# Attention on 32-row and 32-column parts of TensorE, and expert offsets loaded by the pair

**Profile.** The page is one execution under the profiler, slowest core; times in us unless marked ns, Lnnn a source line. Parts: engine busy times, 40 slices in busy tenths (PEclk is TensorE's granted clock), DMA queues, the critical chain, the costliest instruction groups (busy, mean ns, idle before and its releaser), DMA issues.

```text
span 1094.1 us, 22297 instructions
## 1 busy us (share of the span) xinstructions
PE 872.6 (80%) x7596; PEld 651.9 (60%) x7597; DVE 726.8 (66%) x1559; ACT 471.7 (43%) x748; POOL 506.3 (46%) x483
## 2 busy tenths in 40 slices
PE   4267376788888888225899979898999899999995
PEld 3224265676667776112576756665776656678884
DVE  6995878655555555657847585766766476857774
ACT  4667734455555554521433334342444523223332
POOL 4858345455675552677536261634121233115631
PEclk9578569999999999755998897897999988999998
DMA  6264324475455567645112020212000001012310
GB/s 252 67 198 138 93 80 122 131 234 158 136 173 166 153 149 125 210 140 166 39 49 64 25 78 10 77 34 62 2 11 11 20 21 59 32 47 83 93 49 20
DMA packets 52400, 103.33 MB, mean 94 GB/s; under 512 B 8624, under 2 KB 31152, under 8 KB 52208
## 3 DMA queue, kind: packets, MB, share of 16 engines
q1 hardware_dynamic: 35920, 57.62, 16.1%
q0 software_dynamic: 16416, 44.85, 15.8%
HBM read 70.72 MB, written 29.62 MB: 92 GB/s over the span
## 4 chain that ended last, share of the span: by engine, by line
PE 51%; DVE 21%; POOL 11%; issue 10%; ACT 4%; DMA 2%; DVEq 0%; SPq 0%; POOLq 0%; ACTq 0%
PE ps L1898 13%; PE ps L1899 12%; PE ps L1900 12%; POOL HT L644 8%; DVE X L1596 3%; DVE act_s L1461 2%; PE ps L2211 2%; PE ps L2208 2%; PE ps L2049 2%; DVE nm L1537 1%; PE ps L2158 1%; PE ps L2155 1%; PE ps L2024 1%; DVE stats L1082 1%; PE ps L2178 1%
## 5 line engine op out<-in xcount | busy, mean ns | idle before, releaser
L631 POOL DMA_INDIRECT HT<-h_rows,decs x160 | 155.9, 974 | 136.2 <-PE ps L2024 74.8
L644 POOL DMA_INDIRECT HT<-y_rows,slot_of x128 | 134.2, 1049 | 73.1 <-issue 36.0
L996 ACT ACTIVATE TM<-ps 128x768 f32<-128x768 f32 x64 | 51.9, 811 | 169.2 <-PE ps L2188 169.1
L1898 PE MATMUL ps<-big,stage 128*128 x320 | 88.4, 276 | 0.3 <-ACT stage L906 0.3
L1899 PE MATMUL ps<-big,stage 128*128 x320 | 88.4, 276 | 0.0
L1537 DVE TENSOR_REDUCE nm<-ps 128x4 f32<-128x768 f32 x64 | 61.0, 953 | 40.9 <-PE ps L2158 40.7
L1900 PE MATMUL ps<-big,stage 128*128 x320 | 87.8, 274 | 0.0
L906 ACT ACTIVATE stage<-ps 128x1024 f16<-128x1024 f16 x80 | 80.8, 1011 | 13.4 <-PE ps L2024 12.7
L1596 DVE SCALAR_TENSOR_TENSOR X<-HT,weight_of,X 128x256 f32 (+1 forms) x128 | 65.5, 512 | 24.7 <-DMA HT<-y_rows,slot_of 15.5
L1461 DVE COPY act_s<-ps 128x512 f16<-128x512 f16 x80 | 33.9, 424 | 67.2 <-PE ps L2049 66.4
L1898 PE MATMUL ps<-big,H_hi 128*128 (+1 forms) x272 | 74.8, 275 | 3.4 <-DVE H_lo L1728 1.9
(11 more groups left out here) (393 smaller groups left out, 2784.0 us busy)
## 6 DMA issues: line engine op xcount, KB each, us to landing
y_rows<-HT SPq DMA_DIRECT2D x80, 256.0 KB
ew_raw<-in_wexp SPq DMA_DIRECT2D x14, 384.0 KB, 3.5
qa<-in_wexp SPq DMA_DIRECT2D x13, 384.0 KB, 3.4
TM<-in_wrest SPq DMA_DIRECT2D x9, 480.0 KB, 4.1
pc_raw<-in_wexp SPq DMA_DIRECT2D x7, 384.0 KB, 3.6
HT<-h_rows,decs POOLq DMA_INDIRECT x160
ew_raw<-in_wrest SPq DMA_DIRECT2D x5, 480.0 KB, 4.3
TM<-in_ctx SPq DMA_DIRECT2D x4, 512.0 KB, 8.4
```

The source lines that it names most:

```text
L631: nc.gpsimd.indirect_dma_start(out=G[:, s % BODY, 2 * D * j:2 * D * j + 2 * D], out_offset=None, in_=h_rows, in_offset=bass.IndirectOffset ...
L644: nc.gpsimd.indirect_dma_start(out=Z[:, (g // 2) * TOP_K + k, :], out_offset=None, in_=y_rows, in_offset=bass.IndirectOffsetOnAxis(ap=slot ...
L1898: nc.tensor.matmul(o, a_hi, b_hi, start=start, stop=False, **kw)
```

**Old kernel.**

| what | before |
|---|---|
| median of 3 runs | 1097.54 us |
| the profiled execution's own time | 1095.78 us |
| its span in the trace | 1094.1 us |
| TensorE matmuls, busy | 872.6 us (80%) |
| VectorE, busy | 726.8 us (66%) |
| ScalarE, busy | 471.7 us (43%) |
| GpSimd, busy | 506.3 us (46%) |

**Reference program.**

```python
h = hidden_states.reshape(-1, Hd)
g = silu(einsum('th,eih->tei', h, w_gate))
u = einsum('th,eih->tei', h, w_up)
routed = einsum('tei,ehi->th', g * u * combine[:, :, None], w_down)
...
q, k, v = heads(query @ Wq.T + bq), heads(key @ Wk.T + bk), heads(value @ Wv.T + bv)
scores = einsum('bhqd,bhkd->bhqk', q, k) / sqrt(D_HEAD)
local = abs(idx[:, None] - idx[None, :]) <= WINDOW // 2       # WINDOW = 128
scores = where(local[None, None, :, :], scores, -inf)
attn = softmax(scores, axis=-1)
ctx = einsum('bhqk,bhkd->bhqd', attn, v)
return ctx.transpose(0, 2, 1, 3).reshape(B, S, D_MODEL) @ Wo.T + bo
```

**Modification.** Scores: the queries are no longer copied by DMA into four buffers that hold one part of 32 rows each and zeros elsewhere; the matmuls read 32 rows of queries, keys, selector and maxima, and the two heads of a step alternate. Values: the values are the stationary operand, 32 columns for each head (16 high, 16 low), and the probabilities stream; four heads write four parts of 32 rows of one bank, and ones in place of values give the sums in another bank. The context comes out with features on the partitions, so the transposes of it go, while the output projection has four groups of 128 rows instead of two, its weight rows being repeated. The context is divided by a reciprocal of 512 elements a lane instead of 16.

Experts: the products of gate and up of a pair come ahead of the down products of an earlier pair, on TensorE and VectorE, and two offsets are loaded for each pair instead of twelve for each body. Some steps change engines or places: the rows of the queries and the high part of the values move to ScalarE, and the rows of six batches (two before) for the feed-forward layer are normalised and turned during the last two batches of attention.

```diff
 def tile_body(i):
-    at = offsets(3 * BODY)
     for q in range(BODY):
         s = i * BODY + q
         tile_turn(s, q)
+        if later(i) or q >= 1:
+            tile_gate_up(s - 1, (q - 1) % BODY, offsets((q - 1) % BODY))
         if later(i) or q >= 3:
-            tile_down(s - 3, (q - 3) % BODY, at[2 * q:2 * q + 2])
-        if later(i) or q >= 1:
-            tile_gate_up(s - 1, (q - 1) % BODY, at[2 * q + 4:2 * q + 6])
-        if q == BODY - 1:
-            load_offsets(i + 1)
+            tile_down(s - 3, (q - 3) % BODY, offsets((q - 3) % BODY))
+        load_offsets((q + 1) % BODY, 2 * BODY * i + 2 * q + EPAD + 2)
         if later(i) or q >= 2:
             tile_turn_hidden(s - 2, (q - 2) % BODY)
...
 # score_columns, after the mask matmuls of both heads
-for kt in range(2):
-    o = ps[:, bank, kt * SPAN:kt * SPAN + SPAN]
-    q = by_group(alone[j])[:, g, kt * WINDOW:kt * WINDOW + SPAN]
-    keys = slice(kt * P, kt * P + P)
-    nc.tensor.matmul(o, headsel[:, at_h, :], nmT[:, kt * WINDOW:kt * WINDOW + SPAN], ...)
-    nc.tensor.matmul(o, by_group(kh[par])[:, g, keys], q, ...)
-    last = nc.tensor.matmul(o, by_group(kl[par])[:, g, keys], q, ...)
+for kt in range(2):
+    at = slice(kt * WINDOW, kt * WINDOW + SPAN)
+    keys = slice(kt * P, kt * P + P)
+    q = by_group(qs[par])[:, g, at]
+    for k, (a, m) in enumerate(((nm_sel[:, g, :], nmT[:, at]), (by_group(kh[par])[:, g, keys], q),
+                                (by_group(kl[par])[:, g, keys], q))):
+        for jj in range(2):
+            sl = slice(32 * (2 * jp + jj), 32 * (2 * jp + jj) + 32)
+            last = nc.tensor.matmul(ps[:, jj, kt * SPAN:kt * SPAN + SPAN], a[sl], m[sl], ...)
...
-def values(b, par, n):
...
-                for first, p in ((True, P_hi), (False, P_lo)):
-                    nc.tensor.matmul(ps[:, bank, w], p[:, n % 4, jj, q_full], v[full], ...)
-                for end, p in ((False, P_hi), (True, P_lo)):
-                    last = nc.tensor.matmul(ps[rows_part, bank, w], p[:, n % 4, jj, q_part], v[part], ...)
+def values(b, par, g):
+    pe.wait_ge(p_split, 8 * b + 2 * g + 2)
...
+    for kt in range(2):
+        at = slice((g % 2) * 2 * P + kt * WINDOW, (g % 2) * 2 * P + kt * WINDOW + SPAN)
+        for first, part in ((True, P_hi), (False, P_lo)):
+            for bank in (6, 7):
+                for j in range(4):
+                    p = part[:, (2 * g + j // 2) % 4, j % 2, kt * SPAN:kt * SPAN + SPAN]
+                    v = V2[par][:, kt * HEADS + 4 * g + j, :] if bank == 6 else ones32
+                    last = nc.tensor.matmul(ps[32 * j:32 * j + 32, bank, at], v, p, ...)
...
 def half_context(b, half):
-    dve.wait_ge(av_done, 8 * b + 4 * half + 4)
-    for qt in range(2):
-        last = nc.vector.tensor_reduce(avs[:, qt, :, :], ps[:, 6 + qt, 0:8 * 2 * HV]..., AX.X, ALU.add)
...
-    step.inc(nc.vector.reciprocal(rc[:, :, :], avs[:, :, :, DH]))
-    step.wait()
-    for qt in range(2):
-        last = nc.vector.tensor_tensor(cx[:, qt, ...], avs[:, qt, :, 0:DH], rc..., ALU.mult)
-    last.then_inc(cx_ready, 1)
+    dve.wait_ge(av_done, GRP * b + 2 * half + 2)
...
+    step.inc(nc.vector.reciprocal(rB, ps[:, 7, :]))
+    step.wait()
+    nc.vector.tensor_tensor(cx[half], ps[:, 6, :], rB, ALU.mult).then_inc(cx_ready, 1)
...
 # TensorE's attend(b, par)
-        if n == 1 and later(b):
-            turn_context(b - 1)
-        if n == 3 and later(b):
+        if n == 4 and later(b):
             project_out(b - 1)
-        if 3 <= n < 7:
-            values(b, par, n - 3)
+        if n in (3, 5, 7):
+            values(b, par, (n - 3) // 2)
+        k = at_step(EARLY_TURN, b, n)
+        if k is not None:
...
+            turn(turns[2], k, at, EARLY_BANK[k], t)
...
-    values(b, par, 4)
     if within(b + 2):
         project_queries(b + 2, par)
-    values(b, par, 5)
     turn_maxima(b + 1)
     project_keys(b + 2)
-    values(b, par, 6)
     project_values(b + 2)
-    values(b, par, 7)
+    values(b, par, 3)
```

More of the change, by code:

```diff
@@ L557, in head_selector @@
             def head_selector():
-                step.inc(nc.gpsimd.memset(headsel[:, :, :], 0.0))
+                step.inc(nc.gpsimd.memset(nm_sel, 0.0))
                 step.wait()
[L561 to L564, removed]
-                    step.wait()
-                for t in alone[:3]:
-                    step.inc(nc.gpsimd.memset(t, 0.0))
+                for row in range(0, P, GRP):
+                    if row % 32 < 2 * GRP:
+                        step.inc(nc.gpsimd.affine_select(out=nm_sel, in_=nm_sel, pattern=[[-1, GRP], [0, P]], base=-row,
+                                                         channel_multiplier=1, compare_op=ALU.not_equal, fill=1.0))
+                        step.wait()
             def rows_lo(n):
@@ L675, in attend @@
                     inverse_root(7 + b, 2 * b + 4, 2 * b + 6)
+                if b == B - 2:
+                    inverse_root(5 + B, 0, FIRST_TILES)
+                if b == B - 1:
+                    inverse_root(6 + B, FIRST_TILES, FFN_EARLY)
                 add_bias(b)
-                if b + 1 == B:
-                    inverse_root(5 + B, 0, FFN_EARLY)
+                if b >= B - 2:
+                    for n in range(3):
+                        rows2_lo(3 * (b - B + 2) + n)
                 if b + 2 < B:
@@ L736, in add_bias2 @@
                     .then_inc(bias2_added, 1)
[L738 to L745, removed]
+            routing_constants()
+            for c in range(NC - 1):
+                add_bias2(c)
+            inverse_root(7 + B, FFN_EARLY, NT)
+            rows2_lo(B - 2)
+            rows2_lo(B - 1)
+            add_bias2(NC - 1)
             def fetch_rows(s):
@@ L971, in key, with context_hi, values_hi, query_rows @@
                 nc.scalar.activation(kh[par], tk, ACT.Copy).then_inc(kh_done, 1)
[L973 to L976, removed]
+            def context_hi(b, half):
+                act.wait_ge(cx_ready, 2 * b + half + 1)
+                since(act, o_done, b)
+                nc.scalar.activation(cT_hi[:, 2 * half:2 * half + 2, :], cx[half].rearrange("p (g n) -> p g n", g=2),
+                                     ACT.Copy).then_inc(c_hi_done, 1)
+            def values_hi(b, par):
+                act.wait_ge(v_out, b + 1)
+                since(act, av_done, GRP * b - GRP)
+                nc.scalar.activation(V2[par][:, :, 0:DH], vt.rearrange("p (n d) -> p n d", d=DH), ACT.Copy)\
+                    .then_inc(v_hi_done, 1)
+            def query_rows(b):
+                act.wait_ge(shift_ready, b + 3)
+                since(act, turns[1].turned, b)
+                for h in range(2):
+                    c = ds(2 * b + h, 1)
+                    last = nc.scalar.activation(rows_st[:, h, :], one(X[:, c, :]), ACT.Identity, bias=shift[:, c],
+                                                scale=rstd[:, c])
+                last.then_inc(turns[1].rows_ready, 1)
             def rows2_hi(n):
                 act.wait_ge(turns[2].rows_ready, n + 1)
-                at = stage_at(n)
-                nc.scalar.activation(H2[:, n, :, 0:D], stage[:, 2 * at:2 * at + 2, :], ACT.Copy)\
+                t, at = rows_home(n)
+                nc.scalar.activation(H2[:, n, :, 0:D], t[:, 2 * at:2 * at + 2, :], ACT.Copy)\
                     .then_inc(r2_hi_done, 1)
@@ L986, in probabilities_hi @@
                 act.wait_ge(exp_done, 8 * b + n + 1)
-                since(act, av_done, 8 * b + n - 3)
+                since(act, av_done, GRP * b + (n - 4) // 2 + 1)
                 nc.scalar.activation(P_hi[:, n % 4, :, :], PT[:, n % 4, :, :], ACT.Copy).then_inc(p_hi_done, 1)
@@ L998, in attend @@
                         probabilities_hi(b, n - 1)
[L999 to L1003, removed]
+                    if n == 1 and later(b):
+                        context_hi(b - 1, 1)
+                    if n == 5 and within(b + 2):
+                        query_rows(b + 2)
+                    if n == 7:
+                        context_hi(b, 0)
+                    k = at_step(EARLY_EVICT, b, n)
+                    if k is not None:
+                        rows2_hi(k)
+                        turn_hi(turns[2], k, EARLY_BANK[k])
                 if within(b + 2):
@@ L1176, in rows2 @@
             def rows2(n):
[L1178 to L1181, removed]
+                t, at = rows_home(n)
+                if n == 0:
+                    dve.wait_ge(turns[1].turned, B)
+                since(dve, turns[2].turned, LAST_USE.get(n, 0))
+                since(dve, r2_lo_done, LAST_USE.get(n, 0))
                 for h in range(2):
                     c = 2 * n + h
-                    last = nc.vector.tensor_scalar(stage[:, 2 * at + h, :], X[:, c, :], mean[:, c:c + 1],
+                    last = nc.vector.tensor_scalar(t[:, 2 * at + h, :], X[:, c, :], mean[:, c:c + 1],
                                                    rstd[:, c:c + 1], ALU.subtract, ALU.mult)
```

(194 more changed lines are left out.)

166 lines of the change are left out of this document (73 added, 93 removed).

**Estimate beforehand.** It took TensorE's wait for VectorE to limit the expert stage, gathers to limit most attention batches and TensorE the last two; 15 + 7 + 10 + 5 = 37 us won gave 1060 us, between 1032 and 1088.

**Effect.** The kernel now needs 0.86% more time.

The kernel after takes 1108.11 us (median of 4 runs, 1102.09 to 1111.27), the kernel before 1099.57 us (4 runs). The ratio is 1.0086, with a 95% interval of 1.0046 to 1.0127: slower by 0.9%. The profiled execution of after is its fastest, 1102.09 us with a span of 1100.4 us; that of before took 1095.78 us.

A forecast was written before the change was run, and what follows sets the result against it.

The forecast's parts named there:

- The expert stage: Before the second expert product, gate and up products fill TensorE's 23.3 us idle gap; 15 us counted as won.
- TensorE's saving: In attention, paired score matmuls and four-wide value matmuls save TensorE 8 to 10 us a batch, minus 1 us for output projection.
- Attention with gathers: In batches with gathers, the gather chain and VectorE's longer reciprocal leave 1 to 2 us a batch won, 7 us in all.
- The last batches and the feed-forward start: Last two batches, bound by TensorE, give 10 us together; six row turns moved ahead give the feed-forward start about 5 us.
- The way to the other side: Serial column parts and reciprocal in gather's chain: some 4 us in each of eight batches, about 1112 us; chance slower 0.08.

**Why the prediction was wrong.**

The forecast was 37 us won, 1060 us; measured were 1108.11 us against 1099.57, 8.5 us lost. The main cause: the division of the context by its sums became a reciprocal of 512 elements a lane, 3.35 us instead of 0.25, twice a batch, and both stand in the chain from one batch's gathers to the next. With a constant written in its place the kernel took 1067.58 us instead of 1108.11, and with the long reciprocal added to the kernel before, and nothing else, 1140.93 us instead of 1095.1.

Point by point:

**The expert stage, 15 us won: right.** The forecast was that gate and up products would fill the 23.3 us in which TensorE waited for the evicted hidden values, and that the offsets, loaded four times a body, would give a part back. The wait fell to 6.6 us, and this part alone, put into the kernel before, took 1080.44 us instead of 1095.1, 14.7 us less. What the loads of the offsets were to give back does not show: TensorE's issue before the turning of the hidden values rose from 10.9 to 17.6 us, but before the turning of the gathered rows it fell from 9.9 to 3.8.

**TensorE's saving, 8 to 10 us a batch less 1 us for the output projection: right in size.** Its busy time in a batch with gathers fell from 44.3 to 35.3 us, although the granted clock fell from 0.86 to 0.72. Parts of the array do run side by side. In the chain of the kernel before, at the lower clock level (1.2 GHz, a granted clock of 0.50 from 606.65 to 609.80 us), a matmul of 192 columns costs 0.16 us:

```profile
608.09 0.16 PE ps L2184
608.25 0.16 PE ps L2186
608.40 0.16 PE ps L2188
```

In the chain of the kernel after, at the same level (0.50 in both pieces), 12 of them cost 1.07 us in the scores, 0.09 each; for the values, 32 cost 1.47 us, 0.046 each:

```profile
516.64 1.07 PE ps L2210 x12
...
825.68 1.47 PE ps L2227 x32
```

That is 1.8 times for pairs of row parts and 3.5 times for four column parts. The Trainium skill's page "TensorEngine Tiling (Array Packing)", section "Theoretical Speedup", gives up to four times for a dimension of at most 32; for the column parts the trace comes near it, and four row parts at once were not tried in any run here.

**Attention with gathers, 1 to 2 us a batch won: the step that failed.** The forecast estimated the long reciprocal rightly, 3 us against 3.35, and called it a price that VectorE pays, but did not add it to the chain in which it stands, twice a batch. Adding it gives about 6 us more against the 1 to 2 us won, so some 5 us lost, and that is what came: the step from gathers to gathers rose from 49.2 to 54.1 us on the mean of three. With the constant it was 48.5 us, 0.7 us won. One batch cut along that chain (us, from the starts of the chain's pieces):

| piece of the chain | before | after | constant for reciprocal |
|---|---|---|---|
| turn of the queries to their projection | 6.5 | 11.0 | 8.4 |
| projection to the end of the last values | 12.3 | 9.9 | 9.4 |
| to the next batch's first gather | 6.4 | 9.3 | 6.6 |
| gathers to the next turn | 23.8 | 24.2 | 24.2 |
| sum | 48.9 | 54.4 | 48.6 |

Of TensorE's 9 us only 2.4 lie on the chain, in the second piece. The first half's reciprocal lengthens the first piece, because the turned queries and the third of the four groups of values come behind it in the order of VectorE, ScalarE and TensorE; the second half's lengthens the third piece, because the rows must be added from the buffers before the next gathers, and come behind it on VectorE. The chain of the kernel after shows both (start, duration, what):

```profile
690.67 1.12 PE ps L1946 x4
...
695.60 3.36 DVE TM L1585
698.96 0.02 issue
698.98 0.70 DVE decs L1587
...
701.69 0.37 PE ps L1927
...
714.21 3.36 DVE TM L1585
```

With the first half moved behind the turned queries, and the third group of values behind the query projection, with all work kept, the kernel took 1076.21 us instead of 1108.11. That VectorE has idle time (38 of 54 us busy in a batch) says nothing about an instruction that stands in the chain.

**The last batches and the feed-forward start, 10 and 5 us won: wrong, in part for the same reason.** From the gathers of batch 7 to a fixed point of the feed-forward layer it took 205.5 us instead of 189.7, so 15.8 us were lost where 15 were forecast as won. With the constant in place of the reciprocal it took 186.4 us: even then 3 us were won and not 15, so the reciprocal is not the whole reason. From the start of the second division of batch 5 to that of batch 7, the last two batches took 68.5 us before (817.83 to 886.32) and 72.8 us with the constant (792.08 to 864.84). TensorE, which had been taken as their bound, was busy 62.9 of these 68.5 us, and with the constant 51.5 of 72.8; VectorE rose from 39.8 to 50.5 us. So the saving on TensorE was there and the 10 us were not, and which wait takes its place is not shown. From that last division to the fixed point it took 34.1 us before and 27.9 us with the constant, so the 5 us of the feed-forward start may well have come.

**The way to the other side came half true.** Its time, 1112 us, was near the measured 1108.11, and its second condition, the reciprocal in the gathers' chain, held; its first, that the column parts don't run side by side, did not. So the time is near in part by luck.

**What to carry to other kernels.**

When a layout makes matmuls cheaper, list what each result needs on its way out in the new layout, with its element count per lane: a division by sums that cost 16 reciprocals a lane became 512. Then place each new duration in the chain of waits before netting it against a saving in busy time; here 9 us of TensorE were worth 2.4 us on the chain of a batch, while 5.3 us less of VectorE, a constant in place of both reciprocals, were worth 5.6. The order of instructions can be worth as much as their time: the first half of a batch's context, its reciprocal with it, behind the turned queries instead of ahead of them gave back 24 us between the profiled executions, 32 us between the medians.

**What the runs showed of the hardware.**

- A reciprocal of 128 x 512 f32 out of PSUM takes 3.35 us on VectorE, a product or a scale and add of the same size 0.68 to 0.69 us: about five times as long. For 16 elements a lane it took 0.25 us.
- A matmul of 192 columns cost 0.16 us on the whole array at a granted clock of 0.50, 0.09 us with two parts of 32 rows in turn, and 0.046 us with four parts of 32 columns in turn.
- TensorE's granted clock was 0.86 in a batch with gathers before, in which it was busy 44.3 of 50.3 us, and 0.72 after, busy 35.3 of 54.2 us. It stayed at 0.72 in a batch of the kernel with the constant that was 4.9 us shorter, so the lower clock does not explain the longer batch. What it costs by itself is not shown: of the four executions of the kernel after, the longest, 1111.27 us, had the lowest mean clock, 0.812, and the shortest, 1102.09 us, the highest, 0.824.
